# The next batch's turned rows and first five rotary products go ahead of this batch's output product, and the residual sums go last

### Which function is being tuned?

```python
x = L0_attn_x                       # 4 x 512 x 256, float32
xn = layernorm(x)
s = L0_attn(xn)     # q, k = rotary(xn @ wq, xn @ wk), 16 heads of 128 and 4 key heads,
                    # v = xn @ wv, window of 64 and 32 front keys, softmax, @ wo
g = silu(L0_ffn(xn))                # ternary weights, silu(gate) * up, rms norm, projection
x = x + s * g
xn = layernorm(x)
s = L1_attn(xn)     # 16 heads of 16, full softmax; output transposed to (d, s, h) order, @ Wo + bo
g = silu(L1_ffn(xn))                # gelu, two products
return x + s * g
```

### What was edited?

The misc jobs of all batches become one list. In it, and in TensorE's and ScalarE's programs, the `xt` jobs and `rope` 0 to 4 of batch b + 1 stand ahead of `wo1` of batch b, and `v0` of batch b + 1 behind it. `Y` moves to another place in its region. VectorE's work on those products stands between the turning of `Y` and the bias sums; the values are copied next; then come all four gate multiplications and then all four residual sums.

```diff
+    front = [("xt", 0, c) for c in range(DC)] + [("rope", r) for r in range(5)]
+    order = [(0, name) for name in front + [("v0",)]]
+    for b in range(B):
+        following = [(b + 1, name) for name in front] if b + 1 < B else []
+        order += [(b, name) for name in misc_jobs()] + following + [(b, ("wo1", t)) for t in range(TT)]
+        order += [(b + 1, ("v0",))] if b + 1 < B else []
...
-        Y = cut(5120, 2, SEQ)
+        Y = cut(7680, 2, SEQ)
...
 # xnT_copies (ScalarE): both xnT copies first, then both xnT_hi copies
+                for c in range(DC) if layer == 0 else ():
+                    nc.scalar.activation(xnT_hi[:, c, :], misc(b, ("xt", 0, c))[:, :], ACT.Copy)\
+                        .then_inc(xhi_ready.sem, 1)
...
 # ScalarE, at the end of batch b
+                if b + 1 < B:
+                    front(b + 1)            # xnT_copies(b + 1, 0), swap(b + 1, 0..4)
...
 # TensorE, at the end of batch b
+                if b + 1 < B:
+                    front(b + 1)            # turn_rows(b + 1, 0), rope_job(b + 1, 0..4)
                 pe.wait_ge(y_ready.sem, y_ready.at(b, 2))
                 for t in range(TT):
                     token_rows(b, ("wo1", t), ...)
+                if b + 1 < B:
+                    values0(b + 1)
...
 # VectorE, at the end of batch b
+                def with_bias(t):
+                    misc_wait(dve, b, ("wo1", t))
+                    nc.vector.tensor_tensor(F[:, t, :], misc(b, ("wo1", t))[:, 0:DIM], bo_bc[:, :], ALU.add)\
+                        .then_inc(sg_step.sem, 1)
+                if b + 1 < B:
+                    low_rows(b + 1)
+                    for r in range(5):
+                        times_cos(b + 1, r)
+                        if r:
+                            times_sin(b + 1, r - 1)
+                    with_bias(0)
+                    times_sin(b + 1, 4)
+                else:
+                    with_bias(0)
+                for t in range(1, TT):
+                    with_bias(t)
+                if b + 1 < B:
+                    values0(b + 1)
+                dve.wait_ge(sg_step.sem, sg_step.at(b, 2 * TT))
                 for t in range(TT):
-                    misc_wait(dve, b, ("wo1", t))
-                    nc.vector.tensor_tensor(F[:, t, :], misc(("wo1", t))[:, 0:DIM], bo_bc[:, :], ALU.add)\
-                        .then_inc(sg_step.sem, 1)
-                    dve.wait_ge(sg_step.sem, sg_step.at(b, TT + 2 * t + 1))
                     nc.vector.tensor_tensor(F[:, t, :], F[:, t, :], TE1[:, t, :], ALU.mult)\
                         .then_inc(sg_step.sem, 1)
-                    add_residual(b, t, TT + 2 * t + 2, x2_ready)
+                for t in range(TT):
+                    add_residual(b, t, 2 * TT + t + 1, x2_ready)
```

More of the change, by code:

```diff
@@ L59, in misc_jobs @@
 def misc_jobs():
-    jobs = [("xt", 0, c) for c in range(DC)] + [("rope", r) for r in range(5)] + [("v0",)]
+    jobs = []
     for s in range(NKV * TT):
@@ L68, in misc_jobs, with misc_order, misc_banks @@
     jobs += [("mt", g) for g in range(1, NG)]
-    jobs += [("wo1", t) for t in range(TT)]
     return jobs
-def misc_banks(jobs):
+def misc_order():
+    front = [("xt", 0, c) for c in range(DC)] + [("rope", r) for r in range(5)]
[4 more added lines that the diff above has]
+        order += [(b + 1, ("v0",))] if b + 1 < B else []
+    return order
+def misc_banks(order):
     bank, turn = {}, 0
-    for name in jobs:
+    for b, name in order:
         if name[0] in ("mt", "down"):
-            bank[name] = 2 if name[0] == "mt" else name[1] % 2
+            bank[b, name] = 2 if name[0] == "mt" else name[1] % 2
         else:
-            bank[name] = turn % 3
+            bank[b, name] = turn % 3
             turn += 1
     before, last = {}, {}
[L83 to L87, removed]
+    for job in order:
+        before[job] = last.get(bank[job])
+        last[bank[job]] = job
     return bank, before
@@ L235, in build @@
         s_bank, t_bank, o_bank, m_bank = bank[0:2], bank[2:4], bank[4], bank[5:8]
-        jobs = misc_jobs()
-        at = {name: n for n, name in enumerate(jobs)}
-        bank_of, before = misc_banks(jobs)
+        order = misc_order()
+        at = {job: n for n, job in enumerate(order)}
+        bank_of, before = misc_banks(order)
         t_ring = t_bank + m_bank[0:2]
-        misc_full = sig("misc_full", len(jobs))
+        misc_full = sem("misc_full")
         L0S, L1S = 2 * NKV * TT, 4 * NH
@@ L331, in released, with misc @@
                 "down": lambda: [(e_ready, n + 1)],
-                "wo1": lambda: [(sg_step, TT + 2 * n + 1)],
+                "wo1": lambda: [(sg_step, TT + n + 1)],
             }[kind]()
-        def misc(name):
-            return m_bank[bank_of[name]]
+        def misc(b, name):
+            return m_bank[bank_of[b, name]]
         def misc_take(pe, b, name):
[L340 to L345, removed]
+            if before[b, name]:
+                b0, earlier = before[b, name]
+                for signal, count in released(earlier):
+                    pe.wait_ge(signal.sem, signal.at(b0, count))
         def misc_done(ins, name):
-            ins.then_inc(misc_full.sem, 1)
+            ins.then_inc(misc_full, 1)
         def misc_wait(eng, b, name):
-            eng.wait_ge(misc_full.sem, misc_full.at(b, at[name] + 1))
+            eng.wait_ge(misc_full, at[b, name] + 1)
         def t_index(u, second):
@@ L367, in turn_job @@
         def turn_job(n):
-            return at[ffn_at(TURN_UNITS[n // 6])[0]] + n % 6
+            return at[0, ffn_at(TURN_UNITS[n // 6])[0]] + n % 6
         def grouped(ap):
@@ L594, in turned_weights @@
                 act.wait_ge(wt_full, k + 1)
-                src = misc(jobs[turn_job(k)])[:, 0:256].bitcast(BF16)
+                src = misc(*order[turn_job(k)])[:, 0:256].bitcast(BF16)
                 if n < 8:
@@ L617, in xnT_copies @@
                     misc_wait(act, b, name)
-                    nc.scalar.activation(xnT[:, c, :], misc(name)[:, :], ACT.Copy)\
+                    nc.scalar.activation(xnT[:, c, :], misc(b, name)[:, :], ACT.Copy)\
                         .then_inc(xnT_ready.sem, 1)
-                    if layer == 0:
-                        nc.scalar.activation(xnT_hi[:, c, :], misc(name)[:, :], ACT.Copy)\
-                            .then_inc(xhi_ready.sem, 1)
+                for c in range(DC) if layer == 0 else ():
+                    nc.scalar.activation(xnT_hi[:, c, :], misc(b, ("xt", 0, c))[:, :], ACT.Copy)\
+                        .then_inc(xhi_ready.sem, 1)
             def swap(b, r):
@@ L627, in swap @@
                     act.wait_ge(rope_done.sem, rope_done.at(b, max(r - 1, 0)))
-                src = misc(("rope", r))
+                src = misc(b, ("rope", r))
                 nc.scalar.activation(sw[0:64, r % 2, :], src[64:128, :], ACT.Copy)\
@@ L665, in half_tanh @@
                     act.wait_ge(h_ready.sem, h_ready.at(b, max(i - 1, 0)))
-                nc.scalar.activation(th[:, i % 2, :], misc(("gate", i))[:, :], ACT.Tanh, scale=0.5)\
+                nc.scalar.activation(th[:, i % 2, :], misc(b, ("gate", i))[:, :], ACT.Tanh, scale=0.5)\
                     .then_inc(th_ready.sem, 1)
@@ L670, in high_part @@
                 misc_wait(act, b, ("qk", j))
-                src = misc(("qk", j))[:, :]
+                src = misc(b, ("qk", j))[:, :]
                 dst = stage[j // 2][:, j % 2, 0, :]
@@ L677, in high_part, with front @@
                     .then_inc(hi_ready.sem, 1)
-            for b in range(B):
+            def front(b):
                 xnT_copies(b, 0)
@@ L683, in _ @@
                     swap(b, r)
+            front(0)
+            for b in range(B):
                 if b == 0:
@@ L715, in _ @@
                     misc_wait(act, b, ("dup", i))
-                    nc.scalar.activation(H16[:, i, 0:SEQ], misc(("dup", i))[:, :], ACT.Gelu,
+                    nc.scalar.activation(H16[:, i, 0:SEQ], misc(b, ("dup", i))[:, :], ACT.Gelu,
                                          bias=b0_sb[:, i:i + 1]).then_inc(gelu_done.sem, 1)
@@ L720, in max_high @@
                     misc_wait(act, b, ("mt", g))
-                    nc.scalar.activation(mr[:, 0, :], misc(("mt", g))[0:4 * GH, 0:P], ACT.Copy)\
+                    nc.scalar.activation(mr[:, 0, :], misc(b, ("mt", g))[0:4 * GH, 0:P], ACT.Copy)\
                         .then_inc(mrhi_ready.sem, 1)
@@ L754, in turn_weights @@
                 if k % 6 < 3:
-                    misc_take(pe, 0, jobs[turn_job(k)])
+                    misc_take(pe, *order[turn_job(k)])
                 else:
                     pe.wait_ge(wt_freed, k - 2)
-                dst = misc(jobs[turn_job(k)])[:, 0:256].bitcast(BF16)
+                dst = misc(*order[turn_job(k)])[:, 0:256].bitcast(BF16)
                 for j in range(4):
@@ L775, in turn_rows @@
                             pe.wait_ge(xn_ready.sem, xn_ready.at(b, layer * TT + t + 1))
```

(62 more changed lines are left out.)

### What did one profiled run look like?

The page is one execution under the profiler, slowest core; times in us unless marked ns, Lnnn a source line. Parts: engine busy times, 40 slices in busy tenths (PEclk is TensorE's granted clock), DMA queues, the critical chain, the costliest instruction groups (busy, mean ns, idle before and its releaser), DMA issues.

```text
span 1075.1 us, 14422 instructions
## 1 busy us (share of the span) xinstructions
PE 929.8 (86%) x5184; PEld 571.6 (53%) x5184; DVE 667.7 (62%) x1656; ACT 492.8 (46%) x983; POOL 281.2 (26%) x216
## 2 busy tenths in 40 slices
PE   4646888799888999989888999979887999979986
PEld 1434556645325677745334667845333767845433
DVE  4987567638646567538746567546746666655753
ACT  4454565042463765131663665231554666222443
POOL 0655465000002676000001577100000658100000
PEclk9868799989898999989988999989899999989988
DMA  6210001154001110046001110027000100018000
GB/s 218 84 34 10 16 20 40 45 147 109 2 2 44 36 50 11 1 105 151 2 2 44 31 50 16 1 64 192 2 2 30 40 25 2 1 44 211 2 2 20
DMA packets 45751, 51.24 MB, mean 48 GB/s; under 512 B 6000, under 2 KB 35440, under 8 KB 45680
## 3 DMA queue, kind: packets, MB, share of 16 engines
q1 hardware_dynamic: 42976, 47.47, 16.2%
q10 hardware_dynamic: 2384, 1.79, 0.5%
q0 software_dynamic: 320, 1.05, 0.3%
HBM read 37.44 MB, written 12.58 MB: 47 GB/s over the span
## 4 chain that ended last, share of the span: by engine, by line
PE 65%; DVE 19%; ACT 7%; issue 4%; DMA 3%; SPq 2%; POOL 1%; ACTq 0%; DVEq 0%; POOLq 0%
PE bank L784 12%; PE bank L826 6%; PE bank L1025 6%; DVE mx L1362 5%; PE bank L979 5%; PE bank L901 5%; PE bank L885 5%; PE bank L873 5%; PE bank L1010 4%; PE bank L1037 3%; PE bank L967 2%; DVE w1T L1112 2%; PE bank L864 2%; PE bank L838 2%; PE bank L1015 2%
## 5 line engine op out<-in xcount | busy, mean ns | idle before, releaser
L514 POOL TENSOR_TENSOR region<-region 128x512 f32<-128x512 f32 x80 | 109.6, 1369 | 495.6 <-DVE region L1207 490.9
L1362 DVE TENSOR_REDUCE mx<-bank 128x1 f32<-128x512 f32 x256 | 166.7, 684 | 94.2 <-PE bank L979 93.4
L738 ACT ACTIVATE region<-bank 128x512 f32<-128x512 f32 x256 | 132.7, 604 | 74.4 <-PE bank L1015 74.1
L784 PE MATMUL bank<-xnT,wrope 128*128 128x512 f32 x320 | 148.9, 609 | 9.6 <-ACT xnT L618 9.6
L651 ACT ACTIVATE region<-region,nb 128x224 f32<-128x224 f32 (+1 forms) x256 | 97.6, 451 | 108.7 <-DVE nb L1216 108.4
L826 PE MATMUL bank<-V,region 128*128 128x224 f32 x384 | 91.2, 384 | 28.3 <-DVE nb L1216 21.9
L979 PE MATMUL bank<-Kp,Qp 64*128 64x512 f32 x256 | 93.5, 485 | 21.2 <-DVE mx L1362 15.7
L510 POOL TENSOR_TENSOR region<-region,sin_sb 128x512 f32<-128x512 f32 x60 | 78.4, 1307 | 85.5 <-ACT region L631 85.5
L784 PEld LDWEIGHTS bank<-xnT,wrope 128*128 128x128 f32 x320 | 61.8, 197 | 71.0 <-issue 60.2
L826 PEld LDWEIGHTS bank<-V,region 128*128 128x128 f32 x384 | 73.5, 201 | 40.6 <-DVE nb L1216 24.1
L1201 DVE TENSOR_TENSOR region<-bank,cos_sb 128x512 f32<-128x512 f32 x80 | 54.3, 689 | 49.3 <-PE bank L784 49.1
(11 more groups left out here) (130 smaller groups left out, 1495.5 us busy)
## 6 DMA issues: line engine op xcount, KB each, us to landing
wrope<-in_wrope SPq DMA_DIRECT2D x80, 128.0 KB, 2.1
scratch<-region SPq DMA_DIRECT2D x32, 256.0 KB, 3.6
Qp<-scratch SPq DMA_DIRECT2D x64, 128.0 KB, 3.5
Kp<-scratch SPq DMA_DIRECT2D x64, 128.0 KB, 3.6
X<-in_x SPq DMA_DIRECT2D x4, 512.0 KB, 4.2
scratch<-region SPq DMA_DIRECT2D x16, 128.0 KB, 3.6
out<-X SPq DMA_DIRECT2D x16, 128.0 KB, 1.7
wpT<-in_wgu SPq DMA_DIRECT2D x3, 512.0 KB, 11.2
```

What stands on the lines that cost most here:

```text
L514: nc.gpsimd.tensor_tensor(dst, dst, sw[:, r % 2, :], ALU.add)\
L738: nc.scalar.activation(P1[:, n % 8, :], t_ring[n % 4][:, :], ACT.Exp, scale=SCALE1)\
L784: mm = nc.tensor.matmul(misc(name)[:, 0:width], lhs(c), xnT[:, c, :], start=(c == 0), stop=(c == DC - 1))
L1362: nc.vector.tensor_reduce(mx1[:, g % 2, column:column + 1], s_bank[i % 2][:, :], AX.X, ALU.max)\
```

### How long did it take before?

| | |
|---|---|
| median of 3 runs | 1076.05 us (1074.58 to 1078.24) |
| profiled execution | 1076.98 us, span 1075.1 us |
| TensorE matmul busy | 929.8 us (86%) |
| VectorE busy | 667.7 us (62%) |
| ScalarE busy | 492.8 us (46%) |
| GpSimd busy | 281.2 us (26%) |
| chain that ended last | PE 65%, DVE 19%, ACT 7%, issue 4%, DMA 3% |

### What happened to the run time?

The kernel now needs 0.64% more time.

The changed kernel takes 1084.96 us (median of 9 runs, 1080.49 to 1086.13) against 1077.73 us for the kernel before (9 runs): a ratio of 1.0064, 95% interval 1.0046 to 1.0082. It is slower by about 7 us. The profiled execution took 1082.32 us, its span is 1080.5 us.

What follows compares the result with a forecast made beforehand. Between batches a serial chain, not an engine's total, was taken to bound the kernel; 1076 + 5 (three boundaries) + 2.7 (launch end) gave about 1083 us, predicted as 1082.5, range 1077.5 to 1088, slower by over 0.3% at 0.73.

Steps and rivals of the forecast that it cites:

- The front moves up by about 10 us: Head of a batch boundary: first cosine product at about 325.8 instead of 335.88 us, fifth swap's end near 335.2 instead of 345.3.
- The queue gives it back: Sync queue at a boundary: product 5's weights stand behind four stores, so it starts at about 348.5 us, was 348.2.
- VectorE's eight operations: After the values' copies at a boundary: four multiplications and four sums at about 0.45 us each, 3.6 us.
- The low clock: Rotary products 5 and 6 after TensorE's idle time: partly at granted clock 0.50, an estimated 1 to 2 us more.
- The end of the launch: After the last bias sum: four multiplications and four sums instead of one of each, nothing overlapping, 2.7 us more.
- 5 + 2.7 us: Whole launch: three boundaries losing about 1.7 us each, 5 us in all, plus 2.7 us at the end.
- The other side: At boundaries: next weights reach TensorE before the stores hold them, about 1066 us; faster by over 0.3% given 0.1.
- 4.4 us less per boundary: Other side's term: scores of unit 1 start about 4.4 us earlier at each of three boundaries, less 2.7 us.

### Why was the prediction right, and which terms were not?

The prediction said about 1082.5 us, slower, because what is gained at the head of a batch boundary is given back at the sync queue. The kernel takes 1084.96 us, 1.0064 times the kernel before (1.0046 to 1.0082). The main cause is the one it named: the weights of rotary product 5 stand, in the sync queue's program, behind four stores that wait for the last residual sum, and TensorE waits 5.5 us for them and comes back at half clock. With the loads of the next batch's rotary weights 5 to 9 put ahead of the stores, and nothing else moved, the kernel takes 1064.08 us, 0.9888 of the kernel before (0.9865 to 0.9910).

- **The front moves up by about 10 us: right.** In it, the next batch's turned rows and first five rotary products go ahead of the output product. First cosine product forecast at 325.8 and seen at 325.03 (335.88 before); last swap's end forecast at 335.2, seen at 334.4; end of the values' products forecast near 341, seen at 340.6.
- **The queue gives it back: right, and a little too large.** The weights were to wait for the stores so long that rotary product 5 starts 0.3 us later than before. Against the start of the last attention products it starts 0.7 us earlier in two boundaries (27.4 against 28.1 us) and 0.3 us later in the third. The mis-sized term is VectorE's eight operations, taken at 0.45 us each, the spacing of a chain in which each waits for the one before. The four multiplications and four sums in a row took 2.77 us, not 3.6; the forecast also rounded their end up, as its own terms give 345.4 us (341 + 0.8 + 3.6) and not 346. Against that, the weights left 0.9 us behind the last sum (344.00 to 344.91) and not 0.4. In the trace these operations take 0.42 us each and start 0.33 to 0.34 us apart, four in 1.42 us. The Trainium skill, "VectorE: DVE Perf Modes", section "Two Vector instructions with no wait between them", has a held instruction start only when every earlier Vector instruction has finished; by that rule these eight, each begun before the one ahead of it had ended, were not held.
- **The low clock, taken at 1 to 2 us a boundary: too small, and it carries the loss.** Behind the wait, products 5 and 6 were to run partly at half clock. The granted clock, 1.00 when TensorE fell idle at 341.7, was 0.54 in the stretch from 346 to 348 and 0.50 up to 352, that is 1.2 instead of 2.4 GHz. Products 5 and 6 took 6.57, 6.74 and 6.10 us instead of 3.60, 8.6 us in all, while product 5 itself came 1.2 us earlier in all. The balance, 7.4 us, is the growth of the three boundaries, each measured from the start of a batch's last attention products to the scores of unit 1 of the next (93.55 to 100.98 us). With five products that nothing reads put into the wait, product 5 started as late, ran at a clock of 1.00 with product 6 in 3.70 us, and the kernel took 1073.98 us, 0.9978 of the kernel before (0.9962 to 0.9993). So given the wait, the step from level to slower, from 0.9978 to 1.0064, is the clock. The Trainium skill, "TensorE: Matmul & The Clock Gate", section "HAM oscillation — how this bites in real kernels", describes waits for transfers that bring TensorE back at the low clock; this trace agrees, with 5.5 us of wait and 2.5 to 3.1 us lost behind it.
- **The end of the launch, taken at 2.7 us more: too large.** There the four multiplications and four sums follow the last bias sum with nothing to overlap them. From the end of the last bias sum to the end of the last residual sum it is 2.81 us, where it was 0.91: 1.9 us more, by the same closer spacing. The whole end, from the start of the last attention products to the end of the span, grew by only 1.1 us (14.45 to 15.51). The last batch's output product took 5.41 us instead of 6.52; it started at 1064.84 us in the kernel before (the 1065.42 given with the profile before is too late) and ran at a granted clock of 0.50 from 1064 to 1070, while in the changed kernel the clock was 0.95, 0.50 and 0.70 in the three stretches from 1068 to 1074. The forecast left this clock out, and one trace of each kernel does not show whether the change brought it.
- **The sum: near, in part by luck.** 5 + 2.7 us were forecast, and the medians differ by 7.2 us. The two traces differ by 5.4 us (spans 1075.1 and 1080.5): 7.4 us more at the boundaries and 1.1 us more at the end, but 2.8 us less in the three stretches between the boundaries (644.2 against 647.0 us) and 0.3 us less ahead of the first. Those stretches hold the same products on TensorE in both kernels, and their length goes with the granted clock: over all traces the six at 0.97 or 0.98 took 212.3 to 214.0 us, the twelve at 0.94 to 0.96 took 215.1 to 218.3 us. So the growth of the boundaries, forecast too small, and that of the end, forecast too large, partly cancel, and the clock between the boundaries, which the forecast did not consider, goes with as much time again. The forecast of 1082.5 us also lies 1.2 us below its own terms (1076 + 5 + 2.7 = 1083.7) without a reason given, and it starts from a median of three runs, 1076.05 us, where nine gave 1077.73. The sign and the mechanism do not rest on this luck.
- **The other side, about 1066 us if the weights reached TensorE before the stores held them: it can be had.** It is what the loads ahead of the stores gave (1064.08 us), and also the residual sums ahead of the values' copies, with the queue untouched (1064.18 us, 0.9875, 0.9851 to 0.9899). Its term, 4.4 us less per boundary, was too small: with the loads ahead of the stores the three boundaries took 18.2 us less than in the kernel before (75.35 against 93.55 us), 5.4 to 6.4 us each. So the moved front is worth some 12 us when the weights are not held, and the order of the residual work and of the queue turned that into a loss of 7.

The other part of the change, all gate multiplications and residual sums after all bias sums, makes no difference that the runs can tell without the moved front: alone in the kernel before it gave 1075.50 us, 0.9987 (0.9969 to 1.0005).

### What carries over to other kernels?

Before moving work ahead of an engine's tail, read what waits for that tail: a queue that issues in program order holds every later load behind a store whose data has become late, although the load needs nothing from it. Put such loads ahead of the store, or do the sums in an idle stretch of their engine. A wait of a few microseconds on TensorE can cost twice, once as a wait and once in the clock of what follows, as it did at the three boundaries here.

### What did the runs show of the hardware beyond what was expected?

An idle time does not always bring the low clock. The 3.1 us without matmuls ahead of the output product at the first boundary of the kernel before was followed by a clock of 0.50 from 324 to 328; here is the first half of that, from the kernel before:

```profile
324.00:326.00 2.00, 1.73 (x4) 1.46 (x5) 0.22 (x1) 0.00 (x0) 0.00 (x0) 0.50 0.00 0
```

The same 3.1 us in the kernel before with only its residual sums put last, which at this boundary run behind this stretch, left the clock at 1.00:

```profile
322.00:324.00 2.00, 0.00 (x0) 0.00 (x0) 1.93 (x4) 0.00 (x0) 0.00 (x0) 1.00 0.00 0
324.00:326.00 2.00, 1.75 (x8) 1.57 (x9) 0.62 (x2) 0.00 (x0) 0.00 (x0) 1.00 0.00 0
326.00:328.00 2.00, 1.97 (x10) 1.38 (x8) 0.85 (x2) 0.00 (x0) 0.00 (x0) 1.00 0.00 0
```

That boundary was 3.0 us shorter (28.47 against 31.49). What decided between the two is not shown, as each kernel was traced once. The idle time of 5.5 us in the changed kernel was followed by the low clock at all three boundaries of its trace.
